# Attention: the row of maxima goes from ScalarE's queue straight into the query tile, ahead of it the placement of queries and keys

**Profile.** One profiled execution on the slowest core, in us unless ns is written; L12 is line 12 of the kernel. 1 busy time (PEld: TensorE's weight loads), 2 busy tenths in 40 slices (PEclk: granted clock), 3 DMA queues, 4 the chain that ended last, 5 costly groups with the idle time before them and its releaser, 6 DMA issues. The chain is left out here.

```text
span 3821.6 us, 55074 instructions
## 1 busy us (share of the span) xinstructions
PE 3274.1 (86%) x19930; PEld 2164.5 (57%) x19930; DVE 2237.2 (59%) x5503; ACT 1342.5 (35%) x2390; POOL 975.4 (26%) x926
## 2 busy tenths in 40 slices
PE   5639996889999999999999999999998677739998
PEld 3428886544554554554554545545543455628887
DVE  6766665466556556566466466475464344366665
ACT  5503332133243243243243243342333333313333
POOL 4315553221111111111111112111110232214554
PEclk8669998889899898999899999999998878869999
DMA  8723332432432432432432523433321544313331
GB/s 284 239 26 100 108 104 95 132 117 86 108 117 86 112 113 86 135 90 86 135 90 86 142 83 104 124 93 93 103 86 43 187 154 138 110 20 96 105 104 47
DMA packets 195973, 417.33 MB, mean 109 GB/s; under 512 B 39750, under 2 KB 48966, under 8 KB 195680
## 3 DMA queue, kind: packets, MB, share of 16 engines
q1 hardware_dynamic: 166592, 346.36, 30.8%
q0 software_dynamic: 29120, 67.45, 5.6%
HBM read 267.79 MB, written 174.33 MB: 116 GB/s over the span
## 5 line engine op out<-in xcount | busy, mean ns | idle before, releaser
L1366 ACT ACTIVATE att_probs<-banks 128x1024 f32<-128x1024 f32 (+3 forms) x768 | 588.3, 811 | 994.0 <-PE banks L1627 991.8
L1473 DVE CUSTOM_DVE_ANT_0 banks<-banks,att_hide_k 128x128 f32<-128x128 f32 (+3 forms) x1024 | 496.2, 502 | 577.1 <-PE banks L1591 574.6
L1591 PE MATMUL banks<-att_ks,att_qs 96*128 96x512 f32 (+3 forms) x1536 | 575.3, 429 | 113.4 <-DMA att_ks<-rope_tmp 77.8
L1591 PEld LDWEIGHTS banks<-att_ks,att_qs 96*128 96x128 f32 x1536 | 296.2, 204 | 615.6 <-DVE att_mxp L1473 332.0
L1627 PE MATMUL banks<-att_qs,att_ks 97*128 97x512 f32 (+3 forms) x1536 | 450.9, 398 | 0.2 <-ACT att_probs L1366 0.2
L1476 DVE TENSOR_REDUCE att_mxp<-banks 128x1 f32<-128x512 f32 x512 | 352.1, 688 | 112.1 <-PE banks L1591 110.8
L1309 POOL TENSOR_TENSOR att_ra<-att_ra,att_roped_hi 128x512 fp32r<-128x512 f32 x128 | 160.6, 1275 | 959.8 <-ACT att_roped_hi L1351 959.8
L1647 PE MATMUL banks<-att_probs,att_v 128*32 128x512 f32 (+3 forms) x3072 | 360.8, 545 | 0.3 <-ACT att_acc L1374 0.3
L1647 PE MATMUL banks<-att_probs,att_ones 128*32 128x512 f32 (+3 forms) x3072 | 350.4, 531 | 0.0
L1627 PEld LDWEIGHTS banks<-att_qs,att_ks 97*128 97x128 f32 x1536 | 275.6, 209 | 28.5 <-ACT att_probs L1366 11.1
L1315 POOL TENSOR_TENSOR att_acc<-att_acc,att_den 128x512 f32<-128x512 f32 x64 | 82.2, 1284 | 727.3 <-DVE att_den L1492 727.3
(11 more groups left out here) (224 smaller groups left out, 5649.8 us busy)
## 6 DMA issues: line engine op xcount, KB each, us to landing
att_qs<-rope_tmp SPq DMA_DIRECT2D x96, 512.0 KB, 6.8
att_ks<-rope_tmp SPq DMA_DIRECT2D x96, 512.0 KB, 12.7
ffn_route_x<-x SPq DMA_DIRECT2D x32, 1024.0 KB, 6.7
x_rows<-ffn_route_x SPq DMA_DIRECT2D x32, 1024.0 KB, 6.6
att_wqk<-weight_parts SPq DMA_DIRECT2D x32, 1024.0 KB, 13.5
rope_tmp<-att_roped_hi SPq DMA_DIRECT2D x64, 512.0 KB, 3.0
rope_tmp<-att_ra SPq DMA_DIRECT2D x64, 512.0 KB, 3.0
att_xt<-x SPq DMA_DIRECT2D x16, 1024.0 KB, 16.2
```

The costliest lines, as they stand in the source:

```text
L1366: nc.scalar.activation(probs[:, t % 2, 2 * hp:2 * hp + 2, first:QB], s_bank[hp][:, :, first:QB], ACT.Exp, scale=SCALE).then_inc(exp_done, 1)
L1473: nc.vector.tensor_tensor_reduce(out=bank, in0=bank, in1=hide_k[:, QB - (k1 - k0):], scale=1.0, scalar=-BIG, op0=ALU.add, op1=ALU.max, acc ...
L1591: nc.tensor.matmul(w_bank[c % 2][:, 0:k1 - k0], qs[0:3 * HD, u.g % 2, h, i * P:(i + 1) * P], ks[0:3 * HD, u.g % 2, h, k0:k1], start=True, ...
```

**Starting point.**

| | us |
|---|---|
| time, median of 3 (3825.36 to 3836.85) | 3833.35 |
| profiled execution, its own time | 3823.32 |
| its span | 3821.6 |
| TensorE matmul busy | 3274.1 (86%) |
| VectorE busy | 2237.2 (59%) |
| ScalarE busy | 1342.5 (35%) |

**Computes.**

```python
q = split_heads(_bitlinear(x, w_q)); k = split_heads(_bitlinear(x, w_k)); v = split_heads(_bitlinear(x, w_v))
q = _apply_rope(q, cos, sin); k = _apply_rope(k, cos, sin)
scores = jnp.einsum('bhqd,bhkd->bhqk', q, k) * scale
scores = jnp.where(causal[None, None], -jnp.inf, scores)
probs = jax.nn.softmax(scores, axis=-1)
y = jnp.einsum('bhqk,bhkd->bhqd', probs, v)
...
x = x + 0.5 * _L0_ffn_ref(_layernorm(x, axis=-1), L0_ffn_router_w, L0_ffn_Wa, L0_ffn_Wb)
x = x + _L0_attn_ref(_layernorm(x, axis=-1), L0_attn_w_q, L0_attn_w_k, L0_attn_w_v, L0_attn_w_o)
x = x + 0.5 * _L0_ffn_ref(_layernorm(x, axis=-1), L0_ffn_router_w, L0_ffn_Wa, L0_ffn_Wb)
```

**Patch.** SyncE no longer moves the row of maxima. ScalarE, once it has copied the row into `mrow`, issues one transfer from its own queue, from the 32 partitions of `mrow` into partition 96 of `qs`, without the stop in DRAM. In SyncE's program `place` of u+2 now follows the first store of y directly, and waits for `rope_stored` by itself.

```diff
@@ def place(u, free): (SyncE)
                 if free is not None:
+                    sp.wait_ge(rope_stored, u.at(64, 64))
                     sp.wait_ge(s_filled, free)
@@
-            def place_mrow(u):
-                sp.wait_ge(mrow_copied, u.at(1, 1))
-                sp.dma_start(mrow_tmp[:], mrow[:].bitcast(F32)).then_inc(mrow_stored, 16)
-                sp.wait_ge(mrow_stored, u.at(16, 16))
-                sp.dma_start(qs[3 * HD:3 * HD + 1, u.g % 2].rearrange("o h t -> o (h t)").bitcast(F32),
-                             mrow_tmp.rearrange("(o r) t -> o (r t)", o=1)).then_inc(mrow_placed, 16)
@@ def body(u): (SyncE)
                 store_y(u, 0)
-                if exists(u.plus(1)):
-                    place_mrow(u.plus(1))
                 if exists(u.plus(2)):
                     place(u.plus(2), u.at(2 * NS, 2 * NS))
                 store_y(u, 1)
@@
             place(U0.plus(1), None)
-            place_mrow(U0)
             each_unit(body)
@@ def mrow_copy(u): (ScalarE)
                 act.wait_ge(mrow_turned, u.at(1, 1))
-
-                act.wait_ge(mrow_stored, u.at(16, 0))
+                if u.b or u.g:
+
+                    act.wait_ge(mrow_placed, u.at(16, 0))
                 nc.scalar.copy(mrow[:], s_bank[0][0:GH * ST, 0, 0:P]).then_inc(mrow_copied, 1)
+                act.wait_ge(mrow_copied, u.at(1, 1))
+                nc.scalar.dma_start(qs[3 * HD:3 * HD + 1, u.g % 2].rearrange("o h (i t) -> o (h i) t", t=P).bitcast(F32),
+                                    mrow[:].bitcast(F32)).then_inc(mrow_placed, 16)
```

More of the change, by code:

```diff
@@ L1084, in at, with attention_phase @@
         return self.b * (NG * k) + (self.g * k + c)
-def attention_phase(nc, psum, nbatch, x_src, wqk_src, wv_src, cos_src, sin_src, y_dst, rope_tmp, mrow_tmp):
+def attention_phase(nc, psum, nbatch, x_src, wqk_src, wv_src, cos_src, sin_src, y_dst, rope_tmp):
     with ExitStack() as ctx:
@@ L1173, in attention_phase @@
         mrow_copied = sem("mrow_copied")
-        mrow_stored = sem("mrow_stored")
         mrow_placed = sem("mrow_placed")
@@ L1742, in build @@
     rope_tmp = scratch("rope_tmp", [2, 2, 2 * P, SEQ], F32)
-    mrow_tmp = scratch("mrow_tmp", [GH * ST, P], F32)
     with nc.psum_tensor("banks", [P, 8, D], F32) as psum:
         feed_forward(nc, psum, "ffn1", x, xs, x1, a, raw_src=a["w_qkvo"], parts_dst=parts)
-        attention_phase(nc, psum, nbatch, x1, qk_parts, parts[2 * NG:3 * NG], a["cos"], a["sin"], att, rope_tmp, mrow_tmp)
+        attention_phase(nc, psum, nbatch, x1, qk_parts, parts[2 * NG:3 * NG], a["cos"], a["sin"], att, rope_tmp)
         feed_forward(nc, psum, "ffn2", x1, xs, y, a, y_src=att, wo_src=parts[3 * NG:])
```

**Predicted.** TensorE was taken to bound the attention, busy for all but some 8% of the time. The terms -78 - 4 + 4 + 5 gave -73 us, about 3760 us, 8 times in 10 between 3730 and 3805 us.

**Effect.** New time over old: 0.9604, so faster.

The kernel after the change takes 3675.73 us (median of 4 runs, 3675.17 to 3682.03) against 3829.36 us before (3823.83 to 3836.85): ratio 0.9604, 95% interval 0.9581 to 0.9627. It is 153.6 us faster, where the prediction had 73.

What follows compares the result with a forecast made beforehand.

Steps and rivals of the forecast that it cites:

- The wait for queries and keys would go in full: At unit boundaries in the attention: transfers start about 8.4 us earlier, so TensorE's whole 77.8 us wait goes.
- The short way of the row: Row of maxima in one hop, not two: credited only where no projection hides the row, half of 7.8 us.
- The row would meet the placement, at 5 us in all: In the DMA engines: the row's packets meet the placement's, making the row late in some boundaries, 5 us.
- a row that lands with the last of the placement: At 16 boundaries: the row lands at 906 us, costing about 0.9 us each, some 14 us.
- The way to a slower time: Row's 32 packets served after the placement, 3 us late in all 31 boundaries: about 3844 us; slower given 0.06.
- The last two boundaries, where no projection hides the row, would give back 4 us: Two waits for the row, 7.8 us, lie where no projection hides it; half counted as gained, -4 us.
- ScalarE's issue would cost 4 us: ScalarE's issue of about 0.3 us ahead of the transposes' copies costs up to 14 x 0.3, 4 us.

**Why the prediction was wrong: the wait was priced, the clock behind it was not.**

**The cause of the gain.** The transfers that bring queries and keys for the unit after next are now issued 0.1 us behind the last scores that read the old ones, not 8.4 us. They no longer stand in SyncE's program behind the row of maxima, which is ready only some 7 us after those scores. TensorE had stopped for them 16 times, 77.8 us in all, and after each stop it ran at 1.2 GHz for a while: 6.8 to 20.5 us, 239 us in sum. After the change the 17 waits for the row of maxima leave 37 us at 1.2 GHz. Of the 148 us that the span lost, 61 are waits (77.8 + 7.8 before, 24.6 after) and the rest, about 87, is the clock: TensorE's busy time for the same 19930 matmuls fell by 89 us, and the granted clock over the attention rose from 0.93 to 0.97.

**The step that was missing.** The prediction took a wait as its own length, and its sum (-73 us) had no term for the clock; that term measured 85 to 90 us. The page before showed the granted clock at 0.8 in six of the 23 slices of the attention, and windows of 3 us over one stop of 4.6 us show 1.00 until near its end and 0.50 for most of the 14 us behind it. That the stop is the cause was shown by filling it: with 19 matmuls on throwaway data in each of the 16 waits, and the placement as late as ever, the kernel took 3738.02 us against 3828.29 us, 90.3 us less, with the clock at 1.00 throughout that boundary and 0.98 over the attention. So the clock is more than half of the gain: 87 of the 148 us of the span. The Trainium skill, in "TensorE: Matmul & The Clock Gate", section "HAM oscillation — how this bites in real kernels", describes waits for DMA after which the next tile starts at the low clock, and prices the penalty as the time at the low clock times one half. By that rule the attention would lose (1 - 0.93) x 2198 = 154 us before and (1 - 0.97) x 2052 = 62 us after, an estimate of 92 us gained, from clocks of two digits. The trace agrees roughly: TensorE's busy time in these two stretches fell by 84.7 us.

**The wait for queries and keys would go in full.** Right. An earlier start of 8.4 us was set against a longest wait of 6.1 us, and no wait for the placement is left. Two readings on the way were a little off and change nothing in this term: TensorE wanted the tile 6.3 us after its scores began (905.13 to 911.44), not 5, and went on at 916.03 us, not at the 914 put for the landing.

**The short way of the row gives nothing by itself.** The prediction gave it no term beyond the last boundaries, and that held: with the row sent as in the changed kernel but the placement held until it had landed, the kernel took 3827.83 us, the same as before (ratio 1.0007, 0.9979 to 1.0036). What it does is make the early placement affordable. With the order changed alone, and the row in two hops behind the placement, TensorE waited 90.4 us for the row and the kernel took 3781.79 us. With one hop, still behind the placement in SyncE's queue, it took 3732.33 us; from ScalarE's queue 3675.73 us.

**The row would meet the placement, at 5 us in all.** The mechanism was right, the size too small. With nothing in its way the row lands in 2.1 us; amid the placement it takes 8.9 us and comes about 0.9 us late in all 15 boundaries that have only the projections of queries and keys to hide it, 13.4 us together. The prediction had named 14 us for a row that lands with the last of the placement, and taken 5.

**The way to a slower time** was a row served only after the placement has drained, 3 us late in all 31 boundaries. It was 0.7 to 1.05 us late in 15, 8.8 and 2.4 us in the last two, and in time in the other 14, behind transposes or the projection of values. Even in one queue behind the placement it was 2.1 to 3.3 us late in 15 boundaries, and that kernel took 3732.33 us, still 96 us less than before the change. The row was also taken for 32 packets; the profile after counts 1536 in ScalarE's queue for its 32 transfers, 48 each.

**The last two boundaries, where no projection hides the row, would give back 4 us.** Wrong in sign. In one of them the placement has just been issued when the row is ready, and TensorE's wait for the row grew from 3.9 to 8.8 us; in the other, without a placement, it fell from 3.9 to 2.4. Together 7.8 us became 11.2.

**ScalarE's issue would cost 4 us.** The issue took 0.51 us, not 0.3, but it costs nothing that shows: TensorE's waits in the transposes and behind them are 10.6 and 11.7 us in both kernels.

With its 4 us for the issue the sum was -73 us; the waits measured -61. The waits for the row had been put at about 9 us and measured 24.6, and the 4 us of the issue did not come. The missing clock made the prediction half of the result.

**The row beside the placement.** The Trainium skill, in "DMA: Bandwidth & Descriptors", section "Queues, rings and completion order", says that a DMA engine takes turns between the queues for which it has work, packet by packet. The traces agree only in direction: the row from a queue of its own landed in 8.9 us and behind the placement in the same queue in 10.8, but a transfer of 2.1 us was still held up by 6.8 us.

Left open: what sets the length of a low stretch. In the kernel before, 20.5 us followed a stop of 5.03 us and 6.8 us one of 4.75 us at the same place in the steps of another unit. With the order changed alone the stops stand at the start of a unit, and 6.8 to 10.3 us follow stops of 4.3 to 5.4 us. No run separated the position of a stop from the work that follows it.

**What to carry to other kernels.**

In this kernel a stop of TensorE cost about double its length. Waits and matmul busy time together fell by 150 us with the change, 2.5 times the 61 us of waits. Against the changed kernel, they are 63 us higher with the row behind the placement in one queue, 2.0 times the 31.8 us of waits, and 120 us higher with the order changed alone, 1.8 times the 65.8 us. In another kernel, look at the granted clock in windows of a few us behind each stop, and count half of the time at 1.2 GHz as part of the wait. Transfers that only wait for a buffer should be issued where that buffer comes free, ahead of anything in the same engine's program that becomes ready later. If that puts a small urgent transfer behind a large one, give it one hop and another engine's queue, and count on it landing near the end of the large one (here 8.9 us after its issue, where 2.1 us without).

**What was not expected of the hardware.**

- Filling a wait with useless matmuls saved 90.3 us of 3828: the clock was 1.00 where it had been at 0.50 for most of 14 us.
- A separate queue let a transfer of 16 KB overtake only a part of 3 MB that was under way on the other (8.9 against 10.8 us, and 2.1 us alone), and these 1.9 us decided 56.6 us of the time.
- All 15 stops of 2.1 to 3.3 us, with the row behind the placement in one queue, were followed by 3.4 to 6.8 us at 1.2 GHz; of the 15 stops of 0.7 to 1.05 us in the changed kernel only 5 were, by 3.4 us. Whether those short stops are the cause isn't shown.
- The stretch at 1.2 GHz behind a stop of 4.2 to 6.1 us could last 20.5 us, with TensorE busy by the profile in all of the 20 us from 1487.
